# Eight-core image block: inverse roots as exponentials of logarithms, paired masks, taps requested earlier, head sums as strided reductions

### What is the reference?

```python
x = x + dwconv(x, lpu_w)                                  # 3x3, per channel
x_temp = x                                                # then roll by 4 and 8x8 windows
qn = q / jnp.maximum(jnp.linalg.norm(q, axis=-1, keepdims=True), 1e-12)
kn = k / jnp.maximum(jnp.linalg.norm(k, axis=-1, keepdims=True), 1e-12)
attn = einsum('bhij', qn, kn) * scale + 16.0 * sigmoid(position table)
attn = attn + mask                                        # -100 between regions
attn = jax.nn.softmax(attn, axis=1)                       # over the 16 heads
o = (attn @ v) @ out_w.T
x = rs1 * x_temp + ln(o, gamma1, beta1)                   # (x-m)/sqrt(var+8e-8)
h = einsum('bchw,oc->bohw', x, pw1_w); h = h + dwconv(h, dw_w)
y = pw2 @ (sr_scale * relu(h)**2 + sr_bias)
x = rs2 * x + ln(y, gamma2, beta2)
# then: three shift/adder convolutions with batch norms, a channel attention
# with a 3x3 convolution, and a pixel attention
```

### What does the change do?

- Square root and reciprocal are replaced by ln and exp(-0.5 x) on ScalarE (head norms, layer norms, batch norms); ScalarE's function tables are loaded by explicit instructions, and the placeholder activations that loaded them go.
- The mask's rows are put on both halves of the partitions, one head wide and repeated by the access pattern, so that a mask matmul uses 64 rows; the clearing of the mask tile goes; the masks of image 0's first two banks move ahead of image 1's queries, in place of two fillers.
- The first taps' transfer is issued before the position table's; the pack behind it carries wo and pw1, and the rest of it (dwc, pw2) comes as a pack of its own behind the second taps.
- Probabilities are laid out pair, bank, head, pixel, and the sum over the heads is two strided reductions and one add for each image, where it was four adds.
- Two steps on the shift weights (exponents) move ahead of image 0's normalise; image 1's raw copy moves behind it. Spread matmuls of image 1 use other banks; two more fillers stand ahead of image 1's less_maximum.

```diff
-    "ffn": [("wo", C), ("pw1", HID), ("dwc", HC * TAPS), ("pw2", HC * C)],
+    "ffn": [("wo", C), ("pw1", HID)],
+    "depth": [("dwc", HC * TAPS), ("pw2", HC * C)],
...
-        mask_b = sb("mask_b", [C, 2 * PAIR + NH * WT], BF16)
-        mask_keys, mask_rows = mask_b[:, 0:2 * PAIR].rearrange("k (p m) -> k p m", p=2), mask_b[:, 2 * PAIR:2 * PAIR + NH * WT]
+        mask_b = sb("mask_b", [C, 2 * PAIR + WT], BF16)
+        mask_keys, mask_rows = mask_b[:, 0:2 * PAIR].rearrange("k (p m) -> k p m", p=2), mask_b[:, 2 * PAIR:2 * PAIR + WT]
...
-        prob = sb("prob", [PAIR, B, RG, 2, HG, WT])
+        prob = sb("prob", [PAIR, B, 2, RG, HG, WT])
...
+            taps_of = dram["dw"].rearrange("(m n) -> m n", m=len(DENSE[0]))
+            sp.dma_start(ffw[:, 0].rearrange("p t o -> p (t o)"), taps_of[0].partition_broadcast(C)).then_inc(dw_in[0], 16)
 
             sp.wait_ge(tab_act, 1)
             sp.dma_start(postab.rearrange("s p n -> p s n"), ptab[:, :].rearrange("p (s n) -> p s n", s=2)).then_inc(tab_out, 16)
             sp.wait_ge(tab_out, 16)
             spread_table(sp).then_inc(pos_in, 16)
             sp.wait_ge(pos_in, 16)
-            taps_of = dram["dw"].rearrange("(m n) -> m n", m=len(DENSE[0]))
-            sp.dma_start(ffw[:, 0].rearrange("p t o -> p (t o)"), taps_of[0].partition_broadcast(C)).then_inc(dw_in[0], 16)
             sp.dma_start(tiles["ffn"][:, :], dram["ffn"]).then_inc(ffn_in, 16)
             sp.dma_start(ffw[:, 1].rearrange("p t o -> p (t o)"), taps_of[1].partition_broadcast(C)).then_inc(dw_in[1], 16)
-            for name, s in (("adder", adder_in), ("late", late_in)):
+            for name, s in (("depth", depth_in), ("adder", adder_in), ("late", late_in)):
...
-            pool.memset(mask_b[:, :], 0.0).then_inc(zeroed, 1)
...
             pool.wait_ge(mask_in, 16)
-            pool.wait_ge(zeroed, 13)
-            pool.tensor_copy(mask_b[0:C - WT, :], mask_raw).then_inc(mask_pool, 1)
-            pool.wait_ge(mask_pool, 1)
+            pool.tensor_copy(mask_b[:, :], mask_raw).then_inc(mask_pool, 1)
+
+            def centre(m):
+                pool.wait_ge(dw_in[m], 16)
+                own.link(pool.tensor_scalar(ffw[:, m, CENTRE], ffw[:, m, CENTRE], 1.0, None, ALU.add))
+
+            def fuse(m):
+                pool.tensor_tensor(ffw[:, m], ffw[:, m], pw1[:, C * m:C * m + C].unsqueeze(1).to_broadcast([C, TAPS, C]), ALU.mult).then_inc(ffw_pool, 1)
+
+            centre(0)
+            pool.wait_ge(zeroed, 12)
             for b in range(B):
                 if b == 0:
                     pool.wait_ge(x1_dve, 1)
...
-            act.dma_start(mask_raw, dram["mask"]).then_inc(mask_in, 16)
+            regions = dram["mask"][0:C - WT, 0:2 * PAIR + WT]
+            act.dma_start(mask_raw, bass.AP(regions.tensor, regions.offset, [[0, 2]] + [list(n) for n in regions.ap])).then_inc(mask_in, 16)
+            act.preload_act_table_set("natural_log_exp_and_others")
...
+            act.preload_act_table_set("sigmoid_and_others")
             act.wait_ge(tab_pe, 1)
             act.activation(ptab[:, :], PB[0:WS * SIDE, 3, 0:NH * WS], ACT.Sigmoid).then_inc(tab_act, 1)
             act.wait_ge(zeroed, 6)
-            act.activation(bn_sd, par[:, COL["v"]:COL["v"] + BNS], ACT.Sqrt, bias=eps_bn).then_inc(sd_act, 1)
-            act.wait_ge(zeroed, 8)
+            act.preload_act_table_set("natural_log_exp_and_others")
+            own.link(act.activation(bn_ln, par[:, COL["v"]:COL["v"] + BNS], ACT.Ln, bias=eps_bn))
+            act.activation(bn_t, bn_ln, ACT.Exp, scale=-0.5).then_inc(bn_ready, 1)
...
-                act.activation(rnorm[:, b], PB[:, 6, C + C * b:2 * C + C * b], ACT.Sqrt).then_inc(nrm_act, 1)
+                own.link(act.activation(rnorm[:, b], PB[:, 6, C + C * b:2 * C + C * b], ACT.Ln, bias=eps_n))
+                act.activation(rnorm[:, b], rnorm[:, b], ACT.Exp, scale=-0.5).then_inc(nrm_act, 1)
...
-                    act.activation(prob[:, b, r].rearrange("k p h i -> k (p h i)"), bank(b, r), ACT.Exp).then_inc(exp_act, 1)
+                    act.activation(prob[:, b, :, r].rearrange("k p h i -> k p (h i)"), bank(b, r).rearrange("k (p n) -> k p n", p=2), ACT.Exp).then_inc(exp_act, 1)
...
-            act.activation(junk, junk, ACT.Exp)
...
+            act.wait_ge(depth_in, 16)
...
-            act.activation(junk, junk, ACT.Sqrt)
+
+            def inverse_deviation(b, k):
+
+                own.link(act.activation(ln_r[:, b], bank(b, k)[:, 0:2], ACT.Ln, bias=eps_ln))
+                act.activation(ln_r[:, b], ln_r[:, b], ACT.Exp, scale=-0.5).then_inc(rec_act, 1)
 
             def norm1(b):
                 act.wait_ge(proj_pe, b + 1)
                 act.activation(ln_sq[:, b], bank(b, 3)[:, 0:PX], ACT.Square).then_inc(lsq_act, 1)
                 act.wait_ge(var_pe, b + 1)
-                act.activation(ln_r[:, b], bank(b, 0)[:, 0:2], ACT.Sqrt, bias=eps_ln).then_inc(sd_ln_act, 1)
+                inverse_deviation(b, 0)
...
-                act.activation(ln_r[:, b], bank(b, 1)[:, 0:2], ACT.Sqrt, bias=eps_ln).then_inc(sd_ln_act, 1)
+                inverse_deviation(b, 1)
...
-                own.link(dve.reciprocal(rnorm[:, b], rnorm[:, b]))
...
-                    spread = PB[:, spread_at(k):spread_at(k) + 2, 0:C] if b == 0 else by_half(PB[:, 7, PX * k:PX * k + PX])
+                    spread = PB[:, spread_at(k):spread_at(k) + 2, 0:C] if b == 0 else PB[:, 6:8, C * k:C * k + C]
...
             raw_products(0)
             norms(0)
-            raw_products(1)
+            exponents()
             normalise(0)
             dve.wait_ge(maskl_pool, 1)
             half_masks(0)
+            raw_products(1)
             norms(1)
...
-                dve.wait_ge(sd_act, 1)
-                own.link(dve.reciprocal(bn_t, bn_sd))
+                dve.wait_ge(bn_ready, 1)
                 own.mark(dve.tensor_tensor(bn_scale, par[:, COL["g"]:COL["g"] + BNS], bn_t, ALU.mult))
                 own.link(dve.tensor_tensor(bn_bias, par[:, COL["cb"]:COL["cb"] + BNS], par[:, COL["m"]:COL["m"] + BNS], ALU.subtract))
                 own.mark(dve.tensor_scalar(bn_nscale, bn_scale, -2.0, None, ALU.mult))
                 own.link(dve.tensor_tensor(bn_bias, bn_bias, bn_scale, ALU.mult))
                 own.link(dve.tensor_tensor(bn_bias, bn_bias, par[:, COL["b"]:COL["b"] + BNS], ALU.add))
+                dve.sem_inc(bn_ready, 1)
...
-                    by = prob[:, b].rearrange("k r p h i -> k r (p h i)")
-                    own.mark(dve.tensor_tensor(head_sums[:, b, s], by[:, 2 * s], by[:, 2 * s + 1], ALU.add))
+                    own.mark(dve.tensor_reduce(head_sums[:, b, s, 0:2 * WT].rearrange("k (p i) -> k p i", p=2),
+                                               prob[:, b, :, 2 * s:2 * s + 2].rearrange("k p r h i -> k p i (r h)"), AX.X, ALU.add))
 
             def head_total(b):
                 own.wait()
-                first = head_sums[:, b, 0]
-                by = first.rearrange("k (p h i) -> k p h i", p=2, h=HG)
-                own.link(dve.tensor_tensor(first, first, head_sums[:, b, 1], ALU.add))
-                own.link(dve.tensor_tensor(by[:, :, 0:2], by[:, :, 0:2], by[:, :, 2:4], ALU.add))
-                dve.tensor_tensor(rsum[:, b].rearrange("k (p i) -> k p i", p=2), by[:, :, 0], by[:, :, 1], ALU.add).then_inc(sums_dve, 1)
+                dve.tensor_tensor(rsum[:, b], head_sums[:, b, 0, 0:2 * WT], head_sums[:, b, 1, 0:2 * WT], ALU.add).then_inc(sums_dve, 1)
...
-                    part = prob[:, b, :, p]
+                    part = prob[:, b, p]
...
-            def norm1(b):
-                dve.wait_ge(sd_ln_act, b + 1)
-                dve.reciprocal(ln_r[:, b], ln_r[:, b]).then_inc(rec_dve, 1)
...
-            row_sums(0, range(0, 1))
-            exponents()
-            row_sums(0, range(1, 2))
+            row_sums(0)
...
-                        if b == 0:
-                            ins = mm(PB[:, spread_at(k) + half, 0:C], seltz[P1 * g:P1 * g + P1, g], rnorm[P1 * g:P1 * g + P1, b], start=True, stop=True,
+                        where = PB[:, spread_at(k) + half, 0:C] if b == 0 else PB[:, 6 + half, C * k:C * k + C]
+                        if b == 0 or k == 0:
+                            ins = mm(where, seltz[P1 * g:P1 * g + P1, g], rnorm[P1 * g:P1 * g + P1, b], start=True, stop=True,
                                      tile_position=(P1 * g, 0), skip_group_check=True)
                         else:
-                            ins = mm(PB[:, 7, C * g:C * g + C], seltz[:, g], rnorm[:, b], start=True, stop=True, skip_group_check=True)
+                            ins = mm(where, seltz[:, g], rnorm[:, b], start=True, stop=True, skip_group_check=True)
...
-            def positions(b, some, pairs=range(2)):
+            def positions(b, some, pairs=range(2), first=True):
 
                 for p in pairs:
                     for r in some:
                         lo = WT * (r % 2)
```

(88 more changed lines are left out.)

### What did one profiled run look like?

How to read it: one execution, slowest core, us unless ns; L and a number is a source line. 1 busy time by engine, 2 the same in 40 slices (tenths; PEclk the granted TensorE clock), 3 DMA queues, 4 the chain that set the end, 5 groups by cost and what they waited for, 6 DMA issues and landing times.

```text
span 166.7 us, 3347 instructions; the slowest of 8 cores (161.6 to 166.7 us)
## 1 busy us (share of the span) xinstructions
PE 155.8 (93%) x1317; PEld 102.6 (62%) x1317; DVE 129.7 (78%) x321; ACT 100.4 (60%) x217; POOL 26.8 (16%) x51
## 2 busy tenths in 40 slices
PE   6989999489899999999999999999999997999993
PEld 2577665156589788855556544367765652768782
DVE  1798779995968999967479997499999995442792
ACT  3885649343315134534369997499999994531270
POOL 8396016390000004000000000000000001520000
PEclk9999999956999999999999999959999999999999
DMA  4602699100000000000000000000000000000001
GB/s 102 159 15 63 133 259 314 57 0 4 0 4 0 4 0 0 0 0 0 4 2 0 4 0 0 0 0 4 2 0 4 0 0 0 2 6 0 0 0 63
DMA packets 2163, 5.02 MB, mean 30 GB/s; under 512 B 481, under 2 KB 1187, under 8 KB 2147
## 3 DMA queue, kind: packets, MB, share of 16 engines
q1 hardware_dynamic: 1919, 4.37, 9.6%
q10 hardware_dynamic: 228, 0.43, 1.0%
HBM read 4.48 MB, written 0.32 MB: 29 GB/s over the span
## 4 chain that ended last, share of the span: by engine, by line
PE 76%; DVE 18%; issue 2%; ACT 2%; POOL 0%; DVEq 0%; POOLq 0%
PE PB L1280 19%; PE PB L1270 14%; DVE conv L864 6%; PE PB L1050 5%; PE PB L1246 4%; PE PB L1407 3%; DVE x L719 3%; PE PB L1177 2%; DVE products L816 2%; PE PB L1312 2%; PE PB L1111 2%; PE PB L1448 2%; PE PB L1167 1%; PE PB L1456 1%; PE PB L1479 1%
## 5 line engine op out<-in xcount | busy, mean ns | idle before, releaser
L929 DVE TENSOR_SCALAR prob<-t,adder_pack 128x512 f32<-128x512 f32 (+1 forms) x86 | 33.1, 467 | 0.4 <-PE PB L1280 0.3
L1280 PE MATMUL PB<-products,adder_pack 128*32 128x512 f32 x104 | 30.7, 620 | 0.4 <-ACT products L617 0.4
L1280 PE MATMUL PB<-prob,adder_pack 128*32 128x512 f32 x152 | 31.0, 624 | 0.0
L617 ACT ACTIVATE products<-PB,n3a 128x512 f32<-128x512 f32 x52 | 30.2, 821 | 0.5 <-DVE t L976 0.5
L1270 PE MATMUL PB<-prob,adder_pack 128*32 128x512 f32 (+1 forms) x110 | 20.8, 561 | 0.0
L1270 PE MATMUL PB<-products,adder_pack 128*32 128x512 f32 (+1 forms) x66 | 19.6, 555 | 0.0
L1280 PEld LDWEIGHTS PB<-prob,adder_pack 128*32 128x32 f32 x152 | 14.4, 113 | 8.3 <-DVE prob L929 4.7
L929 DVE TENSOR_SCALAR prob<-t2p,adder_pack 128x512 f32<-128x512 f32 x45 | 17.9, 481 | 0.1
L617 ACT ACTIVATE products<-t2p,n2a 128x512 f32<-128x512 f32 x27 | 16.8, 714 | 1.5 <-issue 1.5
L1246 PE MATMUL PB<-x2p,ffw 128*128 128x256 f32 x72 | 17.4, 382 | 0.0
L1050 PE MATMUL PB<-zeros 128*128 128x512 bf16 x40 | 13.0, 449 | 1.3 <-POOL zeros L394 1.3
(11 more groups left out here) (288 smaller groups left out, 281.9 us busy)
## 6 DMA issues: line engine op xcount, KB each, us to landing
ffw<-in_dw SPq DMA_DIRECT2D x2, 576.0 KB, 8.2
late_pack<-in_late SPq DMA_DIRECT2D x1, 864.0 KB, 12.2
ffn_pack<-in_ffn SPq DMA_DIRECT2D x1, 594.0 KB, 9.0
adder_pack<-in_adder SPq DMA_DIRECT2D x1, 407.5 KB, 10.9
attn_pack<-in_attn SPq DMA_DIRECT2D x1, 386.0 KB, 7.3
products<-in_mask ACTq DMA_DIRECT2D x1, 320.0 KB, 6.8
x_raw<-in_x SPq DMA_DIRECT2D x2, 128.0 KB, 2.9
pos_rows<-postab SPq DMA_DIRECT2D x1, 256.0 KB, 3.5
```

What stands on the lines that cost most here:

```text
L617: act.activation(slot[:, 0:PX] if len(src.shape) == 2 else slot, src, ACT.Abs, bias=bias, scale=0.5).then_inc(unit_act, 1)
L929: dve.tensor_scalar(slot[:, 0:PX] if len(src.shape) == 2 and src.shape[-1] == PX else slot, src, w, None, ALU.max).then_inc(unit_dve, 1)
L1280: ins = mm(PB[P1 * j:P1 * j + P1, 3], sel32[:, P1 - 1 - u % P1:2 * P1 - 1 - u % P1], slot, start=False, stop=False, tile_position=(0, P1 * ...
```

### What were the times without the change?

| | |
|---|---|
| median of 3 runs (lowest to highest) | 168.64 us (168.46 to 169.66) |
| profiled execution: time, span of its slowest core (7) | 168.51 us, 166.7 us |
| spans of cores 0 to 7, us | 166.2, 161.6, 162.9, 166.0, 162.4, 164.5, 162.5, 166.7 |
| mean granted TensorE clock of cores 0 to 7 | 0.979, 1.0, 1.0, 0.979, 1.0, 0.990, 1.0, 0.969 |
| busy on core 7: PE, DVE, ACT, POOL | 93%, 78%, 60%, 16% |
| granted clock in 34 to 38 us: core 7, core 1 | 0.50, 1.00 |
| TensorE idle before its matmul at 34.12 us, core 7 | 2.96 us |
| DMA: taps (two of 576 KB), ffn pack 594 KB, mask 320 KB | 8.2, 9.0, 6.8 us from issue to landing |

### What was predicted before the run?

Bound: short dependent steps between TensorE, VectorE and ScalarE, slowest core setting the time. Slow cores gain 4 to 5 us to core 1's path, then 1.7 and 1.3 (3 us): span near 159.2, plus 1.8, gives 161.0 us, range 159.0 to 163.8.

### What happened to the run time?

New time over old: 0.9864, so faster.

| | before | after |
|---|---|---|
| median of 4 runs (lowest to highest), us | 168.55 (168.38 to 169.66) | 166.56 (166.26 to 166.61) |
| ratio, 95% interval | | 0.9864 (0.9820 to 0.9909) |
| spans of the 8 cores, us | 161.6 to 166.7 | 163.1 to 164.5 |
| TensorE idle before image 1's less-maximum, core 1 | 0.93 us | 1.61 us |
| TensorE idle before image 0's projection, core 1 | none listed | 2.01 us |

The kernel is 1.4% faster, 2.0 us, where 7.6 were forecast. The slowest core's span fell by 2.2 us (166.7 to 164.5), but the fastest core's rose by 1.5 (161.6 to 163.1). So the change took something away from the slow cores and laid something on all of them.

A forecast was written before the change was run, and what follows sets the result against it.

The forecast's parts named there:

- The price of a reduction: Sums over the heads: two strided reductions near 1.2 us each, priced as the maximum over as many elements.
- the second pair: Image 1's two strided reductions in the head sums, priced near 1.2 us each; no wait behind them was named.
- the head total of image 1: Last adds of the second image's head sums: to shrink, part of about 1.3 us gained later.
- The second maximum: Image 1's maximum over the heads: about 1.7 us gained before it, counted from core 1, by cheaper steps and head sums.
- logarithms and paired masks: Before the second maximum: 0.96 us reciprocal becomes a ScalarE pass of about 0.3, gaining 0.7; row-pair masks moved ahead, 0.6.
- The collision of GpSimd's product with VectorE: At the head sums on slow cores: early taps end GpSimd's product before the sums on every core, 4 to 5 us.
- The forecast's own warning: Taps delay attention weights and position table several us, strided reductions cost double: 169.5 us; within 1% 0.04, slower 0.02.
- The clock: Core 7 idles TensorE 2.96 us, then gets half the clock in 34 to 38 us; core 1 keeps 1.0.
- The later gains: After the attention scores: three of four layer norms lose a VectorE stop, image two's head total shrinks, about 1.3 us.

### Why was the prediction wrong: a strided sum costs 1.9 us, not 1.2, and lies on the chain twice?

The main cause of the missing gain is the sum over the heads as two strided reductions. With the adds of before put back, and all else as changed, the kernel took 162.50 us against 166.56: the reductions cost 4.1 of the 5.6 us by which the forecast (161.0 us, range 159.0 to 163.8) missed. By the two ratios to before, 0.986 and 0.963, whose intervals don't overlap, it is 3.9 us. Without the reductions, or with reductions at the forecast's price, the time lies inside the forecast's range.

**The price of a reduction: this step failed.** The forecast priced a reduction of 128x1024 elements at 1.2 us, as the maximum over as many elements. Measured were 1.93 us. With the same reduction over 8 neighbouring elements instead of 8 that lie 256 bytes apart (other elements than the heads, so only the timing counts), one took 1.21 us, and the kernel 162.78 us: it is the stride in SBUF that costs 0.72 us each. The maximum that served as the price also steps over 256 bytes, but in PSUM, and takes 1.22 us. So the price had the right size, and most likely the wrong memory; a maximum out of SBUF or a sum out of PSUM at this step was not timed. The Trainium skill, "Advanced Engine Details and Errata", section "SBUF Cachelines", says that at least two hits on a 16-byte line are needed to absorb the SRAM's access latency and that one line for each access is penalised. The runs agree: 1.21 us with neighbours, 1.93 us at 256 bytes. The sums of before walked along neighbouring pixels. They were also five adds and not four as the forecast counted, 2.77 us an image; at its own price two reductions and one add are 2.7 us (2 x 1.2 + 0.3), so there was next to nothing to win.

**Where the second pair stands: this step was left out.** The forecast counted as a gain that the head total of image 1, the last adds of its sum, gets shorter. It didn't ask what the first part of that sum, now the two reductions, stands ahead of. On VectorE it stands ahead of the copy of image 0's attention output, for which TensorE's projection waits. Before, the two adds there took 1.28 us, and TensorE had no wait at the projection; the reductions take 3.7. On core 1 the projection started at 36.43 us before, at 38.40 after a wait of 2.0 us in the changed kernel, and at 35.31 with the adds back.

**The second maximum.** The second maximum over the heads for image 1 was to come about 1.7 us earlier than on core 1 of before. It came 0.2 us earlier (30.15 to 29.95 us), and with the adds back 1.1 us earlier (29.02). Part of that shortfall is most likely not the change's: the VectorE step ahead of core 1's first matmuls ended 0.66 us later in both these profiled runs than before (12.46 against 11.80 us), and the ends of this step scatter over the cores by as much before as after. With this 0.66 us taken off, the adds-back run comes 1.8 us earlier and the changed kernel 0.9 (an estimate), so that here too the price of the reductions is what failed. What lies ahead of the sums came out a little low: image 0's less-maximum (the subtraction of its maximum on TensorE) started at 24.15 us on the mean of the eight cores before and at 23.18 after, 1.0 us earlier. On cores 3 and 6, where that VectorE step ended at the same time in both, it is 1.2 us, against 1.3 in the forecast for logarithms and paired masks.

**The collision of GpSimd's product with VectorE: right in kind, too high in worth, and not gone on every core.** The forecast gave 4 to 5 us to taps that come early enough for GpSimd's product of them to end before the sums, on every core. On core 7 of before the first sum took 2.77 us beside a 2.72 us product; after, that product runs from 19.9 to 22.5 us and the sums at 24.4 are clear of it. On core 0, the slowest of the profiled run after, it ran from 22.9 to 25.5 us: TensorE had waited 0.8 us for the position table, the weight pack behind the table was issued at 16.9 us (15.7 on core 1), and image 1's scaled queries took 2.35 us instead of 0.87. The second maximum began 1.3 us later there than on core 1 (31.25 against 29.95 us), and the span was 1.3 us longer. Spans of 161.6 to 166.7 us became 163.1 to 164.5. With the taps' transfer put back behind the position table the changed kernel took 167.29 us, 0.7 more (the intervals overlap), and with the adds back as well 164.18 against 162.50, 1.7 more. So 4 to 5 us was too much for this part by itself. The spread of the spans before had a second part, the clock: with the adds back and the taps late the collision was there on four cores, the mean clock was 0.989 or more on all, and the spans were 159.6 to 162.0 us. The Trainium skill, "SBUF — State Buffer", section "SBUF: two separate sides", says that VectorE and GpSimd share one pair of ports under an exclusive lock: whichever starts first holds it for its whole instruction, and the other blocks. By the same section this concerns VectorE instructions in a two-port mode, and those with two SBUF inputs against a GpSimd instruction that reads SBUF. The traces agree: with the taps late, three scaled copies of 0.87 us together took 3.25 us and stood until the product ended, while a reduction with its one SBUF input took 1.98 us beside a product, against 1.93 alone.

**The forecast's own warning.** It named as the strongest way to fail that the early taps delay attention weights and position table by several us and that the reductions cost twice as much, which would give 169.5 us. The second half came true in kind, at 1.6 times the price. The first half came true only in small: in the four profiled kernels with early taps the traces list a wait of TensorE for the table on one or two cores, 0.4 to 0.8 us, and on none in the four with late taps; the attention weights landed 7.2 us after their issue, 7.3 before.

**The clock: read rightly, but its fall didn't go.** The forecast took the idle time and the clock behind it as part of what sets the slow cores apart, and expected them on the path of core 1, whose clock stayed at 1.0. Before, core 7 idled TensorE for 2.96 us and was then granted 0.50 in 34 to 38 us. After, TensorE still idled, since the reductions made new gaps of 1.6 and 2.0 us, and core 7 had 0.76 in 38 to 45 us; core 0 idled 2.66 us and had 0.50 in 34 to 38 us. With fillers (matmuls whose results nobody uses) in both gaps core 7 had 1.00 in the same stretch, and the time was 165.75 us. So about 0.8 of the 4.1 us that the reductions cost goes through the clock (an estimate from two medians whose ratios' intervals overlap), and the rest is plain waiting.

**The later gains: too high.** 1.3 us were counted behind layer norm 1 of image 0, for VectorE stops that go and a shorter head total. On core 1 from the spread of that norm to the end it took 161.6 - 39.20 = 122.4 us before and 160.2 - 38.05 = 122.15 with the adds back: 0.25 us. In the feed-forward part, 47 to 75 us on core 1, the chain ran over VectorE's taps for 33% before and over TensorE's dense 3x3 matmuls for 14%; with the adds back the matmuls had 41%. So TensorE's work stood right behind, and taking time from VectorE moved the limit more than the end; no run tests this by itself.

Sum, from the run with the adds back: 168.5 to 162.5 us is what the other edits give together (6.0 of the 7.6 us forecast), and the reductions take 4.1 back. Of the 1.5 us that is left between 162.5 and 161.0 us, about 1.0 is the later gains that didn't come (1.3 less 0.25, an estimate from core 1). The reductions were not worth it in the old kernel either: with them alone it took 170.48 us against 168.49, ratio 1.009 (1.006 to 1.013).

### What carries over to other kernels?

Price an instruction from a row with the same access pattern in the same memory, not only the same operation and size: here five adds along neighbouring elements (2.8 us) beat two reductions across a 256-byte stride and one add (4.2 us). When an instruction grows or moves on an in-order engine, look at what stands behind it for the other image as well; here the wait it made was at a copy that has nothing to do with the sums. Where cores run one program and their spans differ, compare a fast with a slow core before pricing anything, and don't count the whole gap for the one difference that catches the eye.

### What did the runs show of the hardware that I had not expected?

- A float32 reduction on VectorE out of SBUF, 128x1024 to 128x128, took 1.93 us with its inner step at 256 bytes and 1.21 us with step one; a maximum over 1024 elements at the same step out of PSUM took 1.22 us.
- GpSimd's product of 128x1152 elements held up also VectorE's multiplications by a per-partition scalar, which read one tile and one column: three of them took 3.25 us instead of 0.87. A reduction out of SBUF that began 0.4 us after the product took 1.98 us, against 1.93 alone.
